# A perceiver block on one core: the last batch's numerators ahead of its run sums, and the second head's early batches in a PSUM bank of their own

## The chip, the cores and the metric

The kernel runs on one core of a Trainium2 chip. The metric is the time of one execution on the device in microseconds. TensorE (PE) multiplies, VectorE (DVE) and ScalarE (ACT) do the elementwise work, POOL (GpSimd) does a few reductions across partitions, SP issues most DMAs. The engines run side by side, each through its own queue in order, and wait for one another by counting semaphores (`wait_ge`, `then_inc`).

## What is computed

A block of three layers, each added to x: cross attention to a context, causal self attention, and a ternary-weight FFN. The change touches the cross attention alone:

```python
def _L0_xattn_ref(hidden_states, encoder_hidden_states, Wq, Wk, Wv, Wo, gq, gk):
    q = (hidden_states @ Wq).reshape(B, Sq, H, D)
    k = (encoder_hidden_states @ Wk).reshape(B, Skv, H, D)
    v = (encoder_hidden_states @ Wv).reshape(B, Skv, H, D)
    q = rmsnorm(q, gq)
    k = rmsnorm(k, gk)
    scores = jnp.einsum('bqhd,bkhd->bhqk', q, k) * scale
    attn = jax.nn.softmax(scores, axis=-1)
    out = jnp.einsum('bhqk,bkhd->bqhd', attn, v)
    return out.reshape(B, Sq, H * D) @ Wo
```

There are 8 batches of 64 queries, 1601 context rows of 256 channels, 16 heads of 128. All is float32.

## The kernel before

Every float32 product is three matmuls of rounded halves (`products`, lines 34 to 38: high by high, low by high, high by low). So each operand needs a high part, a cast on ScalarE (`high_...`), and then a low part, a subtraction on VectorE (`low_...`, line 42).

**The softmax.** The context of a batch is cut into 13 tiles of up to 128 rows; the 8 x 13 = 104 tiles go through one long loop. Of a tile u, TensorE makes the scores, VectorE scales them into a ring and takes the maximum off (`subtract_max`, line 1271), ScalarE takes the exponential (line 1900) and casts it into `p_hi` (line 1907), VectorE makes `p_lo` (`numerator_lo`), and TensorE multiplies `p` with the raw context rows (`weighted_context`). Values are not projected per row: the weighted sum of raw context rows is projected head by head afterwards. The denominators are kept by VectorE as a running sum over the tiles (`track_sum`, line 1305).

**The last batch** (tiles 91 to 103) is done in two parts so that its end is short. Tiles 91 to 98 form the first part, with the first maximum; tiles 99 (`second = LAST + PART`) to 103 (N - 1) the second, with the maximum that POOL reduces last (`fq_raw`). The first part's context (banks 4 to 7) is taken out by VectorE, multiplied with the factor between the two maxima (`rescale_context`, line 1287), and its sum likewise (`rescale_sums`, line 1281). That run sum is then split into `run_sum_hi` (ScalarE, `sum_hi`, line 1917) and `run_sum_lo` (VectorE, `sum_lo`), and TensorE adds it over the partitions with a matrix of ones into banks 6 and 7. The second part's denominators are summed in the same banks by the same matrix (`denominators`, lines 674 and 675). Tile 103 is done by `last_context`: first its denominators with the run sums' matmuls inside (lines 672 and 673), then the context products of half 0 (heads 0 to 7) and half 1. The second part's context lies in banks 0 to 3.

**Behind it** ScalarE makes the logarithm and exponential that give a first reciprocal (`last_guess`), VectorE refines it (`last_product`, `last_step`), adds the two parts of the context for four heads at a time (`add_parts(g)`, line 1351) and multiplies with the reciprocal (`divide_parts(g)`, line 1358). Batches 0 to 6 were stored before and are read back into `pc_raw`.

**The head loop.** For each head, `value` (line 753) multiplies wv with the weighted sums `pc` of all batches into one bank (`value_bank`), ScalarE casts that to `oT_hi` (line 2100), VectorE makes `oT_lo`, and `value_output` (line 772) adds oT times wo into the output bank 4 + m for m = 0 to 3. TensorE's order is value(0) for batches 0 to 6, value(0) for batch 7, value(1), then output of head 0, value(2), output of head 1, value(3), value(4), output of head 2, and so on. VectorE's order behind `oT_lo` of head h is `low_wv`, `low_pc`, `low_wo` of head h + 2; head 0 and 1 have parts of the last batch's division between. Head 0's value has bank 4; head 1's has bank 0; both orders are written out by hand. `part_steps` counts the part factors, the rescaled contexts and the added parts.

Of the kernel before, what the change touches and what calls it, by code (L numbers as in the profile page):

```python
# [14 lines left out]
BANK = 512  # L15
# [29 lines left out]
def perceiver_block(nc, x, ctx, ctxT, rest, restT, wq, wk, wkT, wv, wo, gq, gk, w_attn, b_qk, b_v, w_proj, b_proj,  # L45
# [24 lines left out]
    with ExitStack() as whole:  # L70
# [5 lines left out]
        def bank(i, n=1):  # L76
            return ps[:, i * BANK:(i + n) * BANK]
# [472 lines left out]
        def value_bank(head):  # L550
            return AV_BANK if head == 0 else (head + 1) % 2
# [6 lines left out]
        def pe_program(pe):  # L558
# [101 lines left out]
            def denominators(v):  # L660

                n = tiles[v][2]
                hi, lo = numerators(v)
                if v == LAST + PART:
                    pe.wait_ge(part_steps, 3)
                    pe.wait_ge(ones_done, 1)
                if v == N - 1:
                    pe.wait_ge(sum_split, 3)
                for half in range(2):
                    hh, dst = slice(half * BANK, (half + 1) * BANK), bank(PART_SUM_BANK + half)  # L670
                    if v == N - 1:
                        pe.matmul(dst, ones[:], run_sum_hi[:, hh], start=False, stop=False)
                        pe.matmul(dst, ones[:], run_sum_lo[:, hh], start=False, stop=False)
                    pe.matmul(dst, ones[0:n], hi[:, hh], start=v == LAST + PART, stop=False)
                    done = pe.matmul(dst, ones[0:n], lo[:, hh], start=False, stop=v == N - 1)
                    if v == N - 1:
                        done.then_inc(sum_spread, 1)
                return done

# [26 lines left out]
            def last_context():  # L706
# [7 lines left out]
                for half in range(2):  # L714
                    hh = slice(half * BANK, (half + 1) * BANK)
                    for c2 in range(KC):
                        cc = slice(c2 * P, (c2 + 1) * P)
                        done = products(pe, bank(PART_AV_BANK + c2 * 2 + half), c_hi[:, cc], c_lo[:, cc], hi[:, hh],
                                        lo[:, hh], False, True)
                    done.then_inc(av_mm, 1)  # L720

# [31 lines left out]
            def value(head, b0, b1):  # L753
# [3 lines left out]
                pe.wait_ge(pc_lo_done, heads_low(head) - (1 if b1 < B else 0))  # L757
                if head == 0:
                    pe.wait_ge(part_steps, KC + 2)
                elif head < 3:  # L760

                    pe.wait_ge(part_steps, KC + 2 + 2 * KC * head)
                else:
                    pe.wait_ge(oT_lo_done, head - 1)
# [7 lines left out]
            def value_output(m, heads):  # L772
# [3 lines left out]
                pe.wait_ge(wo_lo_done, heads[-1] + 1)  # L776
                if heads[0] == 0 and O_BANK + m >= PART_SUM_BANK:
# [10 lines left out]


            value(0, 0, B - 1)  # L790
            value(0, B - 1, B)
            value(1, 0, B)
# [259 lines left out]
        def dve_program(dve):  # L1052
# [293 lines left out]
            def add_parts(g):  # L1346
                cols, dst, kept = last_heads(g)
                dve.wait_ge(av_mm, KC * (N - 1) + g // 2 + 1)
# [134 lines left out]
            track_sum(second - 3)  # L1483
            track_sum(second - 2)
# [10 lines left out]
            track_sum(second - 1)  # L1495
            numerator_lo(second + 2)
            rescale_sums()
            subtract_max(second + 4)
            numerator_lo(second + 3)
            low_cn(second + 3)  # L1500
            low_cn(second + 4)
            sum_lo()
            numerator_lo(second + 4)
            rescale_context(0)
            for head in range(2):
                low_wv(head)
                low_wo(head)


# [29 lines left out]
            low_pc_early(0)  # L1539
            last_product(quarter[0], 0)  # L1540
            last_step(quarter[0], 1, 2)
            add_parts(0)
# [3 lines left out]
            low_pc_early(1)  # L1546
# [187 lines left out]
        def act_program(act):  # L1734
# [310 lines left out]
            sum_hi()  # L2045
# [44 lines left out]
            high_pc_early(0)  # L2090
            high_pc_early(1)
# [518 lines left out]
```

## Time and profile before

| | us |
|---|---|
| median of 3 runs | 1444.48 (1444.4 to 1444.61) |
| the profiled execution | 1445.53 |
| its span, first to last instruction | 1443.6 |
| granted TensorE clock, mean | 1.000 |
| instructions | 22391 |

How to read it: a timeline has one line per instruction or merged group, with start and length in us; the brackets behind it give the idle time of the engine before it and who ended that. The length of a matmul is its latency (0.39 us for 512 columns); matmuls overlap, so their rate is seen from start to start. Waits group the idle times by the waiting line and by what released it. Windows give the busy time of each engine in a stretch.

### The profile page before, as it was taken

How to read it: one execution, taken by the hardware profiler on the slowest of the kernel's cores; microseconds unless marked ns; L12 is line 12 of the kernel's file. 1: busy time of each engine (PE TensorE's matmuls, PEld its weight loads, DVE VectorE, ACT ScalarE, POOL GpSimd, SP SyncE). 2: the span in 40 equal slices, each digit the busy share in tenths (PEclk: the TensorE clock that was granted, in tenths of full speed). 3: DMA queues.
4: the chain of work that ended last, by engine and by line, in shares of the span. 5: the costliest groups of instructions: out<-in, count | busy, mean ns of one | idle time of the engine just before them, and what ended most of it. 6: DMA issues, size and time to landing. Idle time of an engine off the chain costs nothing.

```text
span 1443.6 us, 22391 instructions
## 1 busy us (share of the span) xinstructions
PE 1428.5 (99%) x6925; PEld 1176.1 (81%) x6925; DVE 1239.7 (86%) x1997; ACT 992.6 (69%) x3681; POOL 149.2 (10%) x114
## 2 busy tenths in 40 slices
PE   9999999999999999999999999999999999999999
PEld 7778888888888888888888888888887887888887
DVE  8756888999999999999999999998899899877644
ACT  5676777776777678677777776777676666656432
POOL 2210000002000200020002002000200210011342
PEclk9999999999999999999999999999999999999999
DMA  6542332322232233212321331122211034631000
GB/s 204 179 136 85 100 96 63 92 77 73 78 92 78 70 98 93 74 55 84 103 68 58 106 103 52 63 70 59 70 59 45 19 107 145 237 152 70 25 1 30
DMA packets 105622, 125.17 MB, mean 87 GB/s; under 512 B 10912, under 2 KB 80288, under 8 KB 104352
## 3 DMA queue, kind: packets, MB, share of 16 engines
q1 hardware_dynamic: 98208, 116.40, 26.0%
q10 hardware_dynamic: 7296, 7.34, 1.5%
q8 instruction: 56, 0.92, 0.2%
q14 instruction: 62, 0.51, 0.1%
HBM read 101.59 MB, written 22.12 MB: 86 GB/s over the span
## 4 chain that ended last, share of the span: by engine, by line
PE 81%; DVE 14%; issue 3%; ACT 2%; DMA 0%; POOL 0%; DVEq 0%; ACTq 0%
PE ps L36 25%; PE ps L38 24%; PE ps L37 24%; DVE ring L1271 3%; DVE p_lo L42 2%; PE ps L994 2%; PE ps L995 2%; PE ps L1013 1%; PE ps L1014 1%; DVE ring L1239 1%; ACT ps L1880 1%; DVE k_sum L1196 0%; ACT recip L1923 0%; DVE wq_lo L42 0%; DVE q_rstd L1151 0%
## 5 line engine op out<-in xcount | busy, mean ns | idle before, releaser
L1880 ACT ACTIVATE ps<-ps 128x128 f32<-128x128 f32 x1212 | 316.6, 261 | 118.9 <-PE ps L38 117.2
L36 PE MATMUL ps<-wk_hi,cT_hi 128*128 128x512 f32 x808 | 315.8, 391 | 1.4 <-ACT sq L1874 0.5
L38 PE MATMUL ps<-wk_hi,cT_lo 128*128 128x512 f32 x808 | 314.5, 389 | 0.0
L37 PE MATMUL ps<-wk_lo,cT_hi 128*128 128x512 f32 x808 | 314.4, 389 | 0.0
L1880 ACT ACTIVATION_READ_ACCUMULATOR ps<-ps 128x1 f32 x1212 | 224.5, 185 | 0.0
L36 PEld LDWEIGHTS ps<-wk_hi,cT_hi 128*128 128x128 f32 x808 | 151.7, 188 | 37.1 <-issue 3.4
L38 PEld LDWEIGHTS ps<-wk_hi,cT_lo 128*128 128x128 f32 x808 | 151.7, 188 | 31.7
L37 PEld LDWEIGHTS ps<-wk_lo,cT_hi 128*128 128x128 f32 x808 | 151.7, 188 | 31.1
L36 PE MATMUL ps<-fq_hi,cT_hi 128*128 128x512 f32 x416 | 161.9, 389 | 0.0
L38 PE MATMUL ps<-fq_hi,cT_lo 128*128 128x512 f32 x416 | 161.9, 389 | 0.0
L37 PE MATMUL ps<-fq_lo,cT_hi 128*128 128x512 f32 x416 | 161.8, 389 | 0.0
L36 PE MATMUL ps<-p_hi,cn_hi 128*128 128x512 f32 x400 | 156.0, 390 | 0.6 <-DVE p_lo L42 0.6
L37 PE MATMUL ps<-p_lo,cn_hi 128*128 128x512 f32 x400 | 155.7, 389 | 0.0
L38 PE MATMUL ps<-p_hi,cn_lo 128*128 128x512 f32 x400 | 155.6, 389 | 0.0
L1271 DVE TENSOR_TENSOR ring<-ring,col_max 128x1024 f32<-128x1024 f32 x99 | 143.7, 1455 | 1.4 <-POOL col_max L2270 1.4
L1239 DVE TENSOR_TENSOR ring<-ps,k_rstd 128x1024 f32<-128x1024 f32 x96 | 117.3, 1221 | 27.6 <-PE ps L38 25.0
L42 DVE TENSOR_TENSOR p_lo<-ring,p_hi 128x1024 fp32r<-128x1024 f32 x104 | 135.4, 1303 | 0.0
L1900 ACT ACTIVATE ring<-ring 128x1024 f32<-128x1024 f32 x104 | 109.4, 1052 | 37.8 <-DVE ring L1271 37.6
L2270 POOL PARTITION_ALL_REDUCE col_max<-run_max x8 | 26.6, 3322 | 975.5 <-DVE run_max L1262 975.5
L1907 ACT CAST p_hi<-ring 128x1024 fp32r<-128x1024 f32 x104 | 108.5, 1043 | 8.7 <-PE ps L38 8.7
L1262 DVE TENSOR_TENSOR run_max<-run_max,ring 128x1024 f32<-128x1024 f32 x88 | 107.8, 1225 | 3.0
L1305 DVE TENSOR_TENSOR run_sum<-run_sum,ring 128x1024 f32<-128x1024 f32 x83 | 101.3, 1221 | 2.9 <-ACT ring L1900 2.4
(253 smaller groups left out, 2626.9 us busy)
## 6 DMA issues: line engine op xcount, KB each, us to landing
cT_raw<-in_ctxT SPq DMA_DIRECT2D x96, 128.0 KB, 2.7
cn_raw<-in_ctx SPq DMA_DIRECT2D x96, 128.0 KB, 2.3
row_raw<-in_wgu SPq DMA_DIRECT2D x32, 256.0 KB, 2.8
w_raw<-in_wguT SPq DMA_DIRECT2D x32, 256.0 KB, 2.7
qk_scratch<-folded ACTq DMA_DIRECT2D x8, 896.0 KB, 4.2
fq_raw<-qk_scratch SPq DMA_DIRECT2D x14, 512.0 KB, 3.9
pc_scratch<-pc_out SPq DMA_DIRECT2D x7, 1024.0 KB, 4.2
pc_raw<-pc_scratch SPq DMA_DIRECT2D x8, 896.0 KB, 8.4
```

The costliest lines, as they stand in the source:

```text
L36: pe.matmul(dst, l_hi, r_hi, start=first, stop=False)
L37: pe.matmul(dst, l_hi, r_lo, start=False, stop=False)
L38: return pe.matmul(dst, l_lo, r_hi, start=False, stop=last)
L42: return dve.tensor_tensor(lo, src, hi.bitcast(F32), ALU.subtract)
L994: pe.matmul(bank(bk)[:, toks], wt[:, blk, k, ws], zT_hi[:, k, toks], start=k == 0, stop=False)
L1239: dve.tensor_tensor(dst, raw, rstd, ALU.mult).then_inc(scaled, 1)
L1262: dve.tensor_tensor(run_max[0:n], run_max[0:n], ring_slot(s), ALU.max).then_inc(maxed, 1)
L1271: dve.tensor_tensor(ring_slot(u), ring_slot(u), top_of[0:n], ALU.subtract).then_inc(shifted, 1)
L1305: dve.tensor_tensor(run_sum[0:n], run_sum[0:n], ring_slot(u), ALU.add).then_inc(summed, 1)
L1880: done = act.activation(head, head, ACT.Square, accum_out=k_sum[:, i, g * GH + h:g * GH + h + 1])
L1900: act.activation(ring_slot(u), ring_slot(u), ACT.Exp).then_inc(exped, 1)
L1907: act.copy(numerators(u)[0], ring_slot(u)).then_inc(p_hi_done, 1)
```

## The change

- VectorE: `track_sum` of tiles 96, 97 and 98 and the rescaling and low part of the run sum move behind subtractions and low parts of later tiles; the low part of tile 103 comes before them. `rescale_context(0)` comes before `sum_lo`. wv_lo and wo_lo of head 1 come behind the early `pc_lo` of head 0, the early `pc_lo` of head 1 ahead of `add_parts(0)`, and `add_parts(0)` ahead of the reciprocal's refinement.
- ScalarE: `sum_hi` moves behind the casts of the first three heads' weights and of head 0's early `pc`.
- TensorE: in `last_context` the run sums' four matmuls come behind the context products of half 0 (`first_part_sums`), no longer inside the denominators. value(1) is split into batches 0 to 6 and batch 7, as value(0) is, and the order is value(0) early, value(1) early, value(0) last, value(1) last.
- The bank of value(1) is 5 and no longer 0. Bank 5 is also the output bank of m = 1, so `value_output(1, [0])` waits for `oT_lo` of head 1.
- Waits on `part_steps` are added for the two values and for `add_parts`, and the waits on `pc_lo_done` of the values follow the new order.

```diff
--- before.py
+++ after.py
@@ -548,7 +548,7 @@
         QK_CHUNKS = [(m0, j) for m0 in (0, 2) for j in range(NQK)]
 
         def value_bank(head):
-            return AV_BANK if head == 0 else (head + 1) % 2
+            return AV_BANK + head if head < 2 else (head + 1) % 2
 
         PW = BANK // P
         HPB = SH // 4
@@ -664,18 +664,19 @@
                 if v == LAST + PART:
                     pe.wait_ge(part_steps, 3)
                     pe.wait_ge(ones_done, 1)
-                if v == N - 1:
-                    pe.wait_ge(sum_split, 3)
                 for half in range(2):
                     hh, dst = slice(half * BANK, (half + 1) * BANK), bank(PART_SUM_BANK + half)
-                    if v == N - 1:
-                        pe.matmul(dst, ones[:], run_sum_hi[:, hh], start=False, stop=False)
-                        pe.matmul(dst, ones[:], run_sum_lo[:, hh], start=False, stop=False)
                     pe.matmul(dst, ones[0:n], hi[:, hh], start=v == LAST + PART, stop=False)
-                    done = pe.matmul(dst, ones[0:n], lo[:, hh], start=False, stop=v == N - 1)
-                    if v == N - 1:
-                        done.then_inc(sum_spread, 1)
+                    done = pe.matmul(dst, ones[0:n], lo[:, hh], start=False, stop=False)
                 return done
+
+            def first_part_sums():
+
+                pe.wait_ge(sum_split, 3)
+                for half in range(2):
+                    hh, dst = slice(half * BANK, (half + 1) * BANK), bank(PART_SUM_BANK + half)
+                    pe.matmul(dst, ones[:], run_sum_hi[:, hh], start=False, stop=False)
+                    pe.matmul(dst, ones[:], run_sum_lo[:, hh], start=False, stop=True).then_inc(sum_spread, 1)
 
             def weighted_context(v, c2):
                 b, t, n = tiles[v]
@@ -718,6 +719,8 @@
                         done = products(pe, bank(PART_AV_BANK + c2 * 2 + half), c_hi[:, cc], c_lo[:, cc], hi[:, hh],
                                         lo[:, hh], False, True)
                     done.then_inc(av_mm, 1)
+                    if half == 0:
+                        first_part_sums()
 
 
             BEHIND_BANK = {0: ((), (), (), ()), 2: ((), (), (0,), (1,)), 4: ((), (0,), (1, 2), (3,))}
@@ -754,13 +757,16 @@
 
                 i, bk = head % NH3, value_bank(head)
                 pe.wait_ge(wv_lo_done, head + 1)
-                pe.wait_ge(pc_lo_done, heads_low(head) - (1 if b1 < B else 0))
-                if head == 0:
+                if head < 2:
+
+                    pe.wait_ge(pc_lo_done, KC * (head + 1) if b1 < B else 2 * KC + head + 1)
                     pe.wait_ge(part_steps, KC + 2)
                 elif head < 3:
 
+                    pe.wait_ge(pc_lo_done, heads_low(head))
                     pe.wait_ge(part_steps, KC + 2 + 2 * KC * head)
                 else:
+                    pe.wait_ge(pc_lo_done, heads_low(head))
                     pe.wait_ge(oT_lo_done, head - 1)
                 for k in range(KC):
                     sums_hi, sums_lo = (pc[:, b0:b1].rearrange("p b q -> p (b q)") for pc in (pc_hi[i][:, k], pc_lo[:, i, k]))
@@ -774,6 +780,8 @@
                 cols = slice(m * P, (m + 1) * P)
                 pe.wait_ge(oT_lo_done, heads[-1] + 1)
                 pe.wait_ge(wo_lo_done, heads[-1] + 1)
+                if heads[0] == 0 and m == 1:
+                    pe.wait_ge(oT_lo_done, 2)
                 if heads[0] == 0 and O_BANK + m >= PART_SUM_BANK:
 
                     pe.wait_ge(sum_refined, 2 * (B - 1) + 3 + O_BANK + m - PART_SUM_BANK)
@@ -788,8 +796,9 @@
 
 
             value(0, 0, B - 1)
+            value(1, 0, B - 1)
             value(0, B - 1, B)
-            value(1, 0, B)
+            value(1, B - 1, B)
             for head in range(H - NH3):
                 for m in range(MT):
                     value_output(m, [head])
@@ -1345,6 +1354,7 @@
 
             def add_parts(g):
                 cols, dst, kept = last_heads(g)
+                dve.wait_ge(part_steps, KC + 2)
                 dve.wait_ge(av_mm, KC * (N - 1) + g // 2 + 1)
                 for c2 in range(KC):
                     part = bank(PART_AV_BANK + 2 * c2 + g // 2)[:, g % 2 * width:(g % 2 + 1) * width]
@@ -1480,8 +1490,6 @@
             numerator_lo(second - 3)
             subtract_max(second - 1)
             numerator_lo(second - 2)
-            track_sum(second - 3)
-            track_sum(second - 2)
             subtract_max(second)
             numerator_lo(second - 1)
             subtract_max(second + 1)
@@ -1492,21 +1500,18 @@
             numerator_lo(second + 1)
             low_cn(second + 2)
             subtract_max(second + 3)
-            track_sum(second - 1)
             numerator_lo(second + 2)
-            rescale_sums()
             subtract_max(second + 4)
+            track_sum(second - 3)
             numerator_lo(second + 3)
             low_cn(second + 3)
             low_cn(second + 4)
+            track_sum(second - 2)
+            numerator_lo(second + 4)
+            track_sum(second - 1)
+            rescale_sums()
+            rescale_context(0)
             sum_lo()
-            numerator_lo(second + 4)
-            rescale_context(0)
-            for head in range(2):
-                low_wv(head)
-                low_wo(head)
-
-
             def low_pc(head):
                 g, h, i = head // GH, head % GH, head % NH3
                 qs = slice(h * TQ, (h + 1) * TQ)
@@ -1536,14 +1541,16 @@
                 low_part(dve, lo[:, k], wa_raw[n][:, k], hi[:, k]).then_inc(wa_lo_done, 1)
 
             quarter, half_1 = [slice(g * width, (g + 1) * width) for g in range(2)], slice(2 * width, HQ)
-            low_pc_early(0)
+            for head in range(2):
+                low_wv(head)
+                low_wo(head)
+                low_pc_early(head)
+            add_parts(0)
             last_product(quarter[0], 0)
             last_step(quarter[0], 1, 2)
-            add_parts(0)
             divide_parts(0)
             add_parts(1)
             low_pc_last(0)
-            low_pc_early(1)
             low_pc_last(1)
             add_parts(2)
             for head in range(H):
@@ -2042,7 +2049,6 @@
             numerator_hi(second + 3)
             high_cn(second + 4)
             exponential(second + 4)
-            sum_hi()
             numerator_hi(second + 4)
             for head in range(NH3):
                 high_wv(head)
@@ -2088,6 +2094,7 @@
                 act.copy(wa_split[n][0][:, k], wa_raw[n][:, k]).then_inc(wa_hi_done, 1)
 
             high_pc_early(0)
+            sum_hi()
             high_pc_early(1)
             last_guess(0)
             last_guess(1)
```

## Rows read from the trace of the kernel before

**Rows 1.** The page's busy times and their shares of the span.

```profile
PE 1428.5 (99%) x6925; PEld 1176.1 (81%) x6925; DVE 1239.7 (86%) x1997; ACT 992.6 (69%) x3681; POOL 149.2 (10%) x114
```

**Rows 2.** TensorE's waits, 1184 to 1300: total us, times, longest.

```profile
PE ps L36 <- DVE p_lo L42: 2.1, 2, 1.7
PE ps L36 <- issue: 1.9, 3, 0.8
```

**Rows 3.** Windows: length, busy us (instructions) by engine, granted clock, DMA share, GB/s.

```profile
1184.00:1218.00 34.00, 31.87 (x138) 25.39 (x137) 33.51 (x37) 22.81 (x32) 4.13 (x1) 1.00 0.62 201
1235.00:1278.00 43.00, 43.00 (x192) 35.60 (x191) 35.36 (x61) 27.77 (x55) 1.58 (x4) 1.00 0.56 195
```

**Rows 4.** Timeline of TensorE, 1193 to 1199: start, length, instruction [idle before].

```profile
1193.09 0.39 PE L38 MATMUL ps<-p_hi,cx_lo 128*128 128x512 f32 x1
1195.19 0.50 PE L36 MATMUL ps<-p_hi,cx_hi 128*128 128x512 f32 x1 [1.72 <-DVE p_lo L42]
...
1198.60 0.50 PE L36 MATMUL ps<-p_hi,cx_hi 128*128 128x512 f32 x1 [0.37 <-DVE p_lo L42]
```

**Rows 5.** Timeline of VectorE, 1190 to 1194: the two sums and what follows.

```profile
1190.33 2.54 DVE L1305 TENSOR_TENSOR run_sum<-run_sum,ring 128x1024 f32<-128x1024 f32 x2
1192.79 1.22 DVE L1271 TENSOR_TENSOR ring<-ring,fq_raw 128x1024 f32<-128x1024 f32 x1
```

**Rows 6.** Timeline of POOL, 1184 to 1240: its one operation there.

```profile
1185.39 4.13 POOL L2283 PARTITION_ALL_REDUCE fq_raw<-run_max  x1 [43.47 <-DVE run_max L1262]
```

**Rows 7.** Timeline of ScalarE, three of its casts between 1190 and 1222.

```profile
1190.39 1.05 ACT L1907 CAST p_hi<-ring 128x1024 fp32r<-128x1024 f32 x1
...
1218.92 0.50 ACT L2078 CAST pc_hi<-pc_raw 128x128 fp32r<-128x128 f32 x2 [1.32 <-DVE pc_raw L1358]
1220.72 0.59 ACT L2100 CAST oT_hi<-ps 128x512 fp32r<-128x512 f32 x1 [1.30 <-PE ps L38]
```

**Rows 8.** Timeline of VectorE, 1210 to 1220.

```profile
1210.03 1.23 DVE L42 TENSOR_TENSOR run_sum_lo<-run_sum,run_sum_hi 128x1024 fp32r<-128x1024 f32 x1 [0.26 <-ACT run_sum_hi L1917]
...
1214.38 0.42 DVE L42 TENSOR_TENSOR wv_lo<-wv_raw,wv_hi 128x256 fp32r<-128x256 f32 x1
...
1215.32 1.16 DVE L42 TENSOR_TENSOR pc_lo<-pc_raw,pc_hi 128x448 fp32r<-128x448 f32 x2
1216.49 0.43 DVE L1325 TENSOR_TENSOR run_sum<-ps,recip 128x256 f32<-128x256 f32 x1
...
1217.41 0.76 DVE L1351 TENSOR_TENSOR pc_raw<-ps,pc_out 128x256 f32<-128x256 f32 x2
1218.20 0.69 DVE L1358 TENSOR_TENSOR pc_raw<-pc_raw,recip 128x512 f32<-128x512 f32 x1
1218.81 0.74 DVE L1351 TENSOR_TENSOR pc_raw<-ps,pc_out 128x256 f32<-128x256 f32 x2
1219.47 1.55 DVE L42 TENSOR_TENSOR pc_lo<-pc_raw,pc_hi 128x128 fp32r<-128x128 f32 x4
```

**Rows 9.** Timeline of TensorE, 1219 to 1233.

```profile
1219.86 0.27 PE L36 MATMUL ps<-pc_hi,wv_hi 128*128 128x64 f32 x1 [0.67 <-issue]
...
1222.57 0.39 PE L36 MATMUL ps<-wo_hi,oT_hi 128*128 128x512 f32 x1
...
1225.06 0.39 PE L38 MATMUL ps<-wo_hi,oT_lo 128*128 128x512 f32 x1
...
1232.06 0.47 PE L36 MATMUL ps<-pc_hi,wv_hi 128*128 128x512 f32 x1 [0.82 <-issue]
```

**Rows 10.** Timeline of VectorE, 1221 to 1227: low parts of heads 0 and 1.

```profile
1221.61 0.68 DVE L42 TENSOR_TENSOR oT_lo<-ps,oT_hi 128x512 fp32r<-128x512 f32 x1
...
1225.94 0.68 DVE L42 TENSOR_TENSOR oT_lo<-ps,oT_hi 128x512 fp32r<-128x512 f32 x1
```

**Rows 11.** Timeline of TensorE: transposes at the start and in full work.

```profile
1.77 3.68 PE L569 MATMUL ps<-ident 128*128 128x128 f32 x16 [1.77 <-POOL ones_col L2228]
...
19.49 0.60 PE L638 MATMUL ps<-ident,q_n 128*128 128x128 f32 x4
```

## The prediction, made before the kernel ran

> **What bounds the kernel now.** I read the page's busy line first: TensorE is busy 99% of the span [rows 1], so a change can gain or lose only where TensorE stands idle. Then TensorE's waits over 1184 to 1300 us [rows 2]: 2.1 us on `p_lo` from VectorE and 1.9 us that the profile puts down to "issue", 4.0 of the few idle microseconds of the whole kernel. The windows [rows 3] say whose they are: from 1184 to 1218 VectorE is busy 33.51 of 34.00 us while TensorE has 31.87; from 1235 to 1278 TensorE is busy 43.00 of 43.00 and VectorE 35.36. So up to about 1235 VectorE's queue sets the pace and TensorE's idle time is only where that shows; behind it TensorE sets it. **A gain counts only if VectorE's list up to there gets shorter or is used better; a loss counts in full if TensorE reaches the saturated stretch later.** The mark I follow is the start of the value projection of head 4, in the kernel before at 1232.06 us [rows 9], the last stall of this stretch. Whatever TensorE does after it is a full queue in both kernels, so its shift is the shift of the end.
>
> **Part 1, the end of the softmax: subtractions and low parts first, sums behind.** Numbers are of tiles; 99 is `second`, 103 the last. Matmuls of 512 columns start 0.227 us apart in full work (1222.57 to 1225.06, eleven steps [rows 9]); I count a gap from start to start less that, which is some 0.15 more than the idle time printed, as that counts from the modelled end. So TensorE stands 1.87 us ahead of the context product of tile 98 (1193.09 to 1195.19) and 0.53 us ahead of tile 99's (next start 1198.60, the twelfth of tile 98 started 1195.19 + 0.11 for a slow first + 11 x 0.23) [rows 4]. In VectorE's queue the two `track_sum` of tiles 96 and 97 lie ahead, at 1190.33; subtract_max(99) starts at 1192.79 behind them [rows 5]: 2.46 us. Moved back, the five operations subtract 99, low part 98, subtract 100, factor_log, low part 99 run 2.46 us earlier. Is each fed? POOL's reduction, whose fq_raw subtract_max(99) waits for, ends at 1189.52 [rows 6], before 1190.33; ScalarE's cast for tile 98 runs 1190.39 to 1191.44 [rows 7], just ahead of the low part at 1191.47. TensorE could then start tile 98 at 1195.19 - 2.46 = 1192.73, but is busy until 1193.32: that stall is gone. It would want tile 99 at 1193.32 + 12 x 0.227 = 1196.04 and gets it at 1198.60 - 2.46 = 1196.14: 0.1 remains, and 0.1 for the slow first. With 12 + 4 matmuls a tile (3.63 us) it asks for tile 100 at 1199.9; VectorE has that low part some 0.4 us ahead, and for 101 to 103 by more, since the sum of tile 98 and the rescaling no longer lie between. So TensorE comes to tile 103 at about 1199.9 + 3 x 3.63 = 1210.8; before, from 1198.60, that sum gives 1213.2: **2.4 us ahead, locally**.
>
> **Part 2, where the sums now fall.** VectorE's list is a full queue, so the order inside it doesn't change what it has done by its end. Low part `pc_lo` of head 0, first batches, started at 1215.32. Ahead of it lay everything that lies ahead of it now, plus wv_lo and wo_lo of head 1 (1214.38 to 1215.32, 0.94 us) and an idle 0.26 ahead of sum_lo at 1210.03 [rows 8]. New start: 1215.32 - 0.94 - 0.26 = 1214.1. The 0.26 was a wait on ScalarE's cast of the run sums, a cast of the shape that takes 1.05 [rows 7]. In the change rescale_context(0), an operation of the same shape as those of 1.22 [rows 5, 8], lies between rescale_sums and sum_lo and covers it, and ScalarE does the weight casts ahead of the cast instead of behind: without that cover the 0.26 comes back. If sum_lo ends 0.94 + 0.1 before, at about 1213.2, the four run-sum matmuls behind the numerators and half 0 (10 matmuls from 1210.8: 1213.1) wait 0.1 to 0.2. TensorE is then through with tile 103 at about 1213.3 + 0.1 + 10 x 0.227 = 1215.7, against 1213.2 + 20 x 0.227 = 1217.8.
>
> **Part 3, from there to head 0's low part.** VectorE, in the new order: pc_lo early of head 0, 1.08 (two take 1.16 and the next operation starts 0.08 before their end, as everywhere in [rows 8]): 1215.2; wv_lo, wo_lo of head 1, 0.94; pc_lo early of head 1, 1.08: 1217.2; add_parts(0), 0.66 (1218.81 to 1219.47): 1217.9; last_product and last_step, 0.92 (1216.49 to 1217.41): 1218.8; divide_parts(0) from there; ScalarE's two casts come 0.72 after its start as in 1218.20 to 1218.92 [rows 7, 8]. VectorE does add_parts(1) meanwhile (0.61 + 0.66), so low_pc_last(0) starts at 1220.1 against 1219.47: +0.6. Before, VectorE did pc_lo early of head 1 behind that point; now it is ahead of it. The second head's early batches (bank 5) do give TensorE 1.2 us of work at 1217.3, but two waits stay: 1216.9 to 1217.3, and 1218.6 to 1220.4, until `pc_lo` of the last batch is there. The product of head 0's last batch starts 1220.4 against 1219.86 [rows 9]; ScalarE's oT_hi(0) follows 0.86 behind it (1220.72), at 1221.3, and takes 0.59; VectorE's oT_lo(0) starts at about **1221.9, against 1221.61** [rows 10]. So all that was won is gone here: head 0's output product starts 1222.6, before 1222.57. Splitting value(1) costs six more small matmuls (0.65 us), in time that was idle anyway.
>
> **Part 4, the wait that is new.** Head 1's values now lie in bank 5, which is also the bank of output tile m = 1. So value_output(1, [0]) waits for oT_lo of head 1, and behind it in TensorE's queue stands everything else: m = 1 to 3 of head 0, value(2), and so on. VectorE has between oT_lo(0) and oT_lo(1) its add_parts(3), two last_product, wv_lo, pc_lo, wo_lo of head 2: 1221.61 to 1225.94 in the rows, 4.33 us without a gap [rows 10]. None of that moves. So oT_lo(1) starts at 1221.9 + 4.33 = 1226.3 and ends 0.68 later; TensorE goes on at 1227.0. It has only three matmuls to fill (1222.6 to 1223.4): **a stall of 3.6 us**, where it did twelve matmuls from 1222.57 to 1225.29 before [rows 9]. From 1227.0: nine matmuls and a slow first 2.15, value(2) 1.36, output of head 1 2.72, value(3) 1.36: value(4) can start at 1234.6. Its operands: oT_hi(2) follows value(2) (1230.5) and VectorE has nothing else then: cast 0.6, oT_lo 0.7, wv_lo 0.4, pc_lo some 1.2 (1.16 for two of nearly that size) [rows 7, 8, 10] and the latencies between, so pc_lo(4) is there near 1233.6, and the stall of 0.97 us ahead of value(4) (0.82 printed) is gone. Shift of the mark: 1234.6 - (1232.06 + 0.08) = **+2.4 us**, and from there TensorE is full in both. ScalarE and the loads that SP queues behind the shifted numerators (the second group of `pc_raw`, earlier by the same shift) feed nobody who waits. The three new waits besides (value heads 0 and 1 on `part_steps`, add_parts on `part_steps`) are met long before: rescale_context(0) lies before sum_lo.
>
> **The sum.** 1443.6 + 2.4 = 1446.0 for the span; 1445.53 + 2.4 = 1447.9 for the profiled execution, which is 1.05 above the median of the three runs; against that median 1444.48 + 2.4 = **1446.9 us** (0.17% slower). Bounds: the new wait costs no less than nothing (then value(2) is bound by pc_lo(2) as before and the mark moves by VectorE's 0.3: +0.2 to +0.3); and if VectorE can't use its idle time, the stall ahead of value(4) stays 0.97: +3.4. I take the worked value, since each operation in it has its own row.
>
> **The clock.** After the longest idle stretch of the rows here, 1.87 us, the granted clock stays at 1.00 (2.4 GHz) [rows 3, 4]. The new stall is twice as long and comes after 6 us in which TensorE was idle for a third or more. What half speed would cost shows at the kernel's start: 16 transposes of 128x128 took 3.68 us, at about 0.23 each, where four take 0.60 in full work, the later ones at some 0.11 [rows 11]. The Trainium skill, page "TensorE: Matmul & The Clock Gate", section "Part 1: The HAM clock gate", has the array's clock fall to 1.2 GHz once the engine has been idle; by that rule the stall would be followed by slow matmuls, and the sum would be that of the first rival.
>
> **Rivals.** (1) *Slower*: the clock falls in or after the stall at 1223 to 1227. From the point where it does, a 512-column matmul costs some 0.2 us more. For: the gap is new and long. Against: no gap in these rows has done it. The price lies between nothing and half speed from the stall to the mark (1227.0 to 1234.6, 7.6 us lost); the nearest row is the slow first group, 3.68 us of work at half speed, which is 1.8 lost [rows 11]. I take 2: 1446.9 + 2 = 1448.9. (2) *No change at all*: the new wait is covered, because VectorE gets to oT_lo(1) sooner than the rows say: the mark moves with oT_lo(0) alone, 1444.48 + 0.3 = 1444.8. Against: the 4.33 us are one unbroken list. (3) *Faster*: the 2.4 us of part 1 survive, which needs VectorE to drop work, and it drops only 0.26 of idle time: 1444.48 - 2.4 = 1442.1. (4) *The change does not do what it says*: ScalarE's cast of 98 or 99 slips and the 1.87 stays in part. Since VectorE's list rules later, this costs at most 0.2: 1447.1, inside the forecast's own range.
>
> **How the numbers follow.** Forecast with rival 4: 0.75, 1446.9, own range 1446.0 to 1448.2; rival 1: 0.14; rival 2: 0.08; rival 3: 0.03. A measurement can tell about 0.2% from no change, which is 2.9 us, to 1447.4. Of the 0.75 I put 0.15 above that line (the sum needs to be short by 0.5 us only), all of rival 1, rival 2 none: slower 0.29, same 0.68, faster 0.03. The range leaves out rivals 2 and 3 (0.11) and the upper part of rival 1 (some 0.06): 1445.0 to 1449.2.
>
> **What would show it.** In the changed kernel's TensorE waits: no 1.7 on `p_lo`; a stall of 3.6 us ahead of the output product's fourth matmul, ended by VectorE's oT_lo; no wait ahead of value(4). In VectorE's timeline: nothing idle up to oT_lo(0), then some 1 us idle ahead of oT_lo(2). I am wrong in part 2 or 3 if oT_lo(0) starts off 1221.9 by more than 0.5 us, in part 4 if oT_lo(1) isn't 4.3 us behind it, and on the clock if the granted clock of 1223 to 1240 is below 1.00 or matmuls there stand over 0.23 apart.

## The result, and the profile after

The changed kernel takes **1449.78 us** in the median of 6 runs (1448.65 to 1450.82), the kernel before beside it 1444.78 (6 runs, 1444.4 to 1445.71): ratio 1.0033, 95% interval 1.0023 to 1.0043. It is slower by 5.0 us, where 1446.9 in a range to 1449.2 was forecast. The profiled execution took 1448.65 us.

The page of the changed kernel, its span, the busy times and the granted clock of TensorE in 40 slices:

```profile
span 1446.9 us, 22407 instructions
...
PE 1430.0 (99%) x6931; PEld 1177.2 (81%) x6931; DVE 1239.3 (86%) x1997; ACT 992.5 (69%) x3681; POOL 149.2 (10%) x114
...
PEclk9999999999999999999999999999999998999999
```

The busy times hardly differ from [rows 1]; one slice of the granted clock is at 8. So the windows of the changed kernel for TensorE (length, busy us, matmuls, granted clock, DMA share, GB/s):

```profile
1184.00:1215.00 31.00, 30.84 (x134) 1.00 0.63 212
1215.00:1219.00 4.00, 2.26 (x10) 1.00 0.00 0
1219.00:1222.00 3.00, 2.75 (x13) 0.61 0.46 137
1222.00:1226.00 4.00, 1.23 (x4) 0.50 0.10 29
1226.00:1230.00 4.00, 4.00 (x10) 0.51 0.32 99
1230.00:1240.00 10.00, 10.00 (x46) 1.00 0.86 299
```

From 1219 to 1230 the clock is at about half: 1.2 GHz and no longer 2.4. TensorE's waits, 1184 to 1300 (total us, times, longest), answer to [rows 2]:

```profile
PE ps L36 <- DVE oT_lo L42: 2.8, 1, 2.8
PE ps L36 <- issue: 1.9, 2, 1.6
PE ps L36 <- DVE yT_lo L42: 0.7, 1, 0.7
```

The wait on `p_lo` is gone and one on `oT_lo` is new, both as forecast. TensorE's timeline, against [rows 4, 9]:

```profile
1216.09 0.44 PE L36 MATMUL ps<-pc_hi,wv_hi 128*128 128x448 f32 x1 [0.29 <-issue]
...
1219.13 0.27 PE L36 MATMUL ps<-pc_hi,wv_hi 128*128 128x64 f32 x1 [1.58 <-issue]
...
1219.46 0.28 PE L36 MATMUL ps<-pc_hi,wv_hi 128*128 128x64 f32 x1
1219.57 0.33 PE L37 MATMUL ps<-pc_lo,wv_hi 128*128 128x64 f32 x1
1219.71 0.40 PE L38 MATMUL ps<-pc_hi,wv_lo 128*128 128x64 f32 x1
...
1222.54 0.63 PE L38 MATMUL ps<-wo_hi,oT_lo 128*128 128x512 f32 x1
1225.94 0.77 PE L36 MATMUL ps<-wo_hi,oT_hi 128*128 128x512 f32 x1 [2.77 <-DVE oT_lo L42]
1226.50 0.63 PE L37 MATMUL ps<-wo_lo,oT_hi 128*128 128x512 f32 x1
...
1229.91 0.40 PE L36 MATMUL ps<-pc_hi,wv_hi 128*128 128x512 f32 x1
...
1235.40 0.39 PE L36 MATMUL ps<-pc_hi,wv_hi 128*128 128x512 f32 x1
```

Three things stand in it. No idle time is printed up to 1216.09. The twelve 64-column matmuls start at 1219.13 after 1.6 us of idle time; their steps are 0.11 up to 1219.57 and then 0.21: the clock fell **there**, ahead of the long stall. And after that stall the nine output matmuls run at 0.43 us, until 1229.9. Counted as in the prediction, the stall is 3.2 us (1222.54 to 1225.94 less 0.23), against 3.6: the slower matmuls ahead of it take up the rest, and from the first output matmul to the fourth it is 4.4 us in both. VectorE, against [rows 8, 10]:

```profile
1212.82 1.15 DVE L42 TENSOR_TENSOR pc_lo<-pc_raw,pc_hi 128x448 fp32r<-128x448 f32 x2
...
1217.47 0.69 DVE L1368 TENSOR_TENSOR pc_raw<-pc_raw,recip 128x512 f32<-128x512 f32 x1
...
1218.75 0.48 DVE L42 TENSOR_TENSOR pc_lo<-pc_raw,pc_hi 128x128 fp32r<-128x128 f32 x2
...
1220.77 0.69 DVE L42 TENSOR_TENSOR oT_lo<-ps,oT_hi 128x512 fp32r<-128x512 f32 x1 [0.87 <-ACT oT_hi L2107]
...
1225.11 0.68 DVE L42 TENSOR_TENSOR oT_lo<-ps,oT_hi 128x512 fp32r<-128x512 f32 x1
...
1232.12 0.69 DVE L42 TENSOR_TENSOR oT_lo<-ps,oT_hi 128x512 fp32r<-128x512 f32 x1 [3.13 <-ACT oT_hi L2107]
```

One line of POOL and one of ScalarE, against [rows 6, 7]:

```profile
1184.08 4.12 POOL L2290 PARTITION_ALL_REDUCE fq_raw<-run_max  x1 [43.47 <-DVE run_max L1271]
```

```profile
1231.51 0.59 ACT L2107 CAST oT_hi<-ps 128x512 fp32r<-128x512 f32 x1 [7.38 <-PE ps L38]
```

POOL's last reduction starts at 1184.08, at 1185.39 in the kernel before, and ahead of it both run the same code; in the runs below it starts between 1183.98 and 1185.75. So I read every trace **from that reduction to the end**: 1443.6 - 1185.39 = 258.2 us before, 1446.9 - 1184.08 = 262.8 after, +4.6. From the start of value(4) to the end it is 211.5 in both (1443.6 - 1232.06; 1446.9 - 1235.40), so the mark of the prediction holds.

### The profile page after: what moved, and what is told of

It reads as the page before. It is cut to its first block, busy times and chain, and to the rows that moved or that the text cites. A ratio compares the mean times of both kernels' runs of the same rounds, so it can differ in the third digit from the quotient of the medians.

```text
span 1446.9 us, 22407 instructions
## 1 busy us (share of the span) xinstructions
PE 1430.0 (99%) x6931; PEld 1177.2 (81%) x6931; DVE 1239.3 (86%) x1997; ACT 992.5 (69%) x3681; POOL 149.2 (10%) x114
## 4 chain that ended last, share of the span: by engine, by line
PE 79%; DVE 15%; issue 3%; ACT 2%; POOL 0%; DMA 0%; DVEq 0%; ACTq 0%
PE ps L36 24%; PE ps L37 24%; PE ps L38 24%; DVE ring L1280 4%; DVE p_lo L42 2%; PE ps L1003 2%; PE ps L1004 2%; PE ps L1022 1%; PE ps L1023 1%; DVE ring L1248 1%; ACT ps L1887 1%; DVE wq_lo L42 1%; DVE k_sum L1205 0%; ACT recip L1930 0%; DVE q_rstd L1160 0%
## 5 line engine op out<-in xcount | busy, mean ns | idle before, releaser
L1248 DVE TENSOR_TENSOR ring<-ps,k_rstd 128x1024 f32<-128x1024 f32 x96 | 117.2, 1221 | 27.6 <-PE ps L38 25.0
L1314 DVE TENSOR_TENSOR run_sum<-run_sum,ring 128x1024 f32<-128x1024 f32 x83 | 101.3, 1220 | 2.8 <-ACT ring L1907 2.4
```

The lines of the kernel that those rows point to most:

```text
L1248: dve.tensor_tensor(dst, raw, rstd, ALU.mult).then_inc(scaled, 1)
L1314: dve.tensor_tensor(run_sum[0:n], run_sum[0:n], ring_slot(u), ALU.add).then_inc(summed, 1)
```

## The experiments

All are told in one table, then one by one. "To the end" is the profiled execution from POOL's last reduction to its last instruction; "clock" is the mean granted clock in the runs. The kernel before had 1444.89 to 1445.04 in the medians beside them.

| kernel | median us | ratio, 95% interval | to the end | clock of its runs |
|---|---|---|---|---|
| before | 1444.9 | | 258.2 | 0.999 to 1.000 |
| the change | 1449.78 | 1.0033 (1.0023 to 1.0043) | 262.8 | 0.996 |
| e1_bank_alone | 1448.95 | 1.0029 (1.0019 to 1.0040) | 262.0 | 0.996 to 0.999 |
| e14_bank_fill | 1447.09 | 1.0013 (1.0004 to 1.0023) | 261.6 | 0.999 to 1.000 |
| e2_order_alone | 1445.02 | 1.0001 (0.9992 to 1.0010) | 259.2 | 0.998 to 1.000 |
| e7_bank0 | 1445.48 | 1.0003 (0.9994 to 1.0013) | 259.5 | 0.998 to 0.999 |
| e4_fill_early | 1449.70 | 1.0035 (1.0022 to 1.0048) | 263.6 | 0.996 to 0.998 |
| e5_fill_stall | 1449.20 | 1.0031 (1.0019 to 1.0042) | 262.8 | 0.997 to 0.999 |
| e3_fill_both | 1448.51 | 1.0022 (1.0012 to 1.0031) | 261.8 | 0.999 to 1.000 |
| e10_fill_three | 1447.13 | 1.0017 (1.0008 to 1.0026) | 260.7 | 1.000 |
| e6_low1_first | 1447.14 | 1.0015 (1.0006 to 1.0024) | 260.3 | 0.997 to 0.998 |
| e12_low1_fill | 1445.47 | 1.0004 (0.9995 to 1.0013) | 258.7 | 1.000 |
| e8_best | 1442.91 | 0.9985 (0.9976 to 0.9994) | 256.1 | 0.998 to 1.000 |
| e9_best_oldorder | 1444.65 | 0.9998 (0.9988 to 1.0007) | 258.8 | 0.999 to 1.000 |
| e11_value4_later | 1443.13 | 0.9985 (0.9976 to 0.9994) | 256.9 | 0.998 to 1.000 |
| e13_value4_fill | 1442.00 | 0.9980 (0.9971 to 0.9988) | 255.4 | 1.000 |

### TensorE kept busy where it stood idle

The theory: 2.4 us are the wait for bank 5, the rest is the clock, which falls when TensorE stands idle. The rival: the clock falls for another reason, or costs nothing. The products added are written to a bank that is free and then overwritten; nobody reads them.

**e3_fill_both**, in the changed kernel:

```diff
             value(0, 0, B - 1)
+            for _ in range(8):
+                pe.matmul(bank(value_bank(1)), ones[:], run_sum_hi[:, 0:BANK], start=True, stop=True)
             value(1, 0, B - 1)
...
                 if heads[0] == 0 and m == 1:
+                    pe.wait_ge(part_steps, KC + 2 + 2 * KC)
+                    for _ in range(14):
+                        pe.matmul(bank(2), ones[:], run_sum_hi[:, 0:BANK], start=True, stop=True)
                     pe.wait_ge(oT_lo_done, 2)
```

> The changed kernel, with TensorE kept busy by products that nobody reads: 8 of 512 columns ahead of value(1) early (1.8 us) and 14 ahead of the fourth output matmul (3.2 us), both in time that it stands idle. My theory: 2.4 us of the loss are the wait for oT_lo of head 1, the rest is the lower granted clock that follows the idle stretches. Then the clock reads 1.00 over 1218 to 1232, the low part of head 1 still ends the wait, and the time is before + 2.4 = 1447.2. Rival: the clock falls for another reason than idleness (or costs nothing): still 0.5 in that stretch and 1449.8.

Measured 1448.51, but its ten runs are two groups: four at a clock of 1.000 took 1446.94 to 1447.54, median 1447.24; six at 0.999 took 1448.45 to 1449.07. The profiled one is of the second kind. Its fourteen products:

```profile
1223.43 4.96 PE L786 MATMUL ps<-run_sum_hi,ones 128*128 128x512 f32 x14
```

At 0.227 each they would take 3.2 us; at the lower clock they took 5.0 and overran the wait they were to fill: the output's fourth matmul came 42.9 us behind the reduction, though `oT_lo` of head 1 was there at 41.6. Where the clock stayed up, the expected number came out.

**e4_fill_early** has only the first eight, **e5_fill_stall** only the fourteen.

> Only the 8 products ahead of value(1) early, so that TensorE is busy from 1215.6 to 1219 where it was idle for 1.75 us; the stall of 3.4 us at 1222 stays. If the idle 1.75 us with the short matmuls behind it took the clock down at 1219.6 and the long stall would not do so by itself: clock 1.00, 1447.2. If the stall does it by itself: clock 1.00 until about 1223, 0.5 behind the stall, nine or more matmuls at 0.43: 1449 to 1450.

> Only the 14 products in the long stall; the idle stretch ahead of value(0) for the last batch stays. The clock falls at 1219.6 as before, by the theory that idleness ahead of it does this; with TensorE busy from 1221.5 on it is back at 1.00 sooner, partly inside the stall: 1447.2 to 1448.5. If only the long stall mattered: clock 1.00 throughout and 1447.2.

e4: 1449.70. The windows of e4 (as above) say why it won nothing:

```profile
1215.00:1219.00 4.00, 4.00 (x20) 1.00 0.00 0
1219.00:1222.00 3.00, 2.54 (x18) 1.00 0.21 69
1222.00:1226.00 4.00, 1.37 (x3) 0.61 0.31 80
1226.00:1230.00 4.00, 3.04 (x7) 0.50 0.12 17
1230.00:1240.00 10.00, 10.00 (x39) 0.84 0.93 324
```

The clock no longer falls at 1219.6, but at about 1223, and stays down until 1233. So the second answer of the expectation: the idle time ahead of value(0) for the last batch took it down first, and without that the next idle stretch does. e5: 1449.20 against 1447.2 to 1448.5 expected, a miss: the clock fell at 1220, ahead of the filled place, and the filling overran as in e3.

**e10_fill_three** is e3 with three more products behind value(1) for the last batch (`pe.wait_ge(part_steps, KC + 2 + 2 * KC)` and three matmuls into bank 2), in the 0.7 us that were left idle.

> The changed kernel with TensorE kept busy in three places by products that nobody reads: 8 ahead of value(1) early, 3 behind value(1) for the last batch (new against e3_fill_both), 14 in the stall. e3_fill_both's runs fell into two groups, 1447.2 at a clock of 1.000 and 1448.6 at 0.999, where the clock fell at 1223 and the filling itself overran. With the 0.7 us filled too, theory: all runs near 1447.2 and 1.000. If the group at 0.999 stays as large, the short 64-column matmuls are enough to take the clock down.

All ten runs at 1.000, median **1447.13**. TensorE's timeline there:

```profile
1220.88 0.93 PE L809 MATMUL ps<-run_sum_hi,ones 128*128 128x512 f32 x3
1221.78 0.50 PE L36 MATMUL ps<-wo_hi,oT_hi 128*128 128x512 f32 x1
1222.12 0.39 PE L37 MATMUL ps<-wo_lo,oT_hi 128*128 128x512 f32 x1
...
1222.58 3.37 PE L786 MATMUL ps<-run_sum_hi,ones 128*128 128x512 f32 x14
1226.11 0.50 PE L36 MATMUL ps<-wo_hi,oT_hi 128*128 128x512 f32 x1 [0.17 <-DVE oT_lo L42]
1226.45 0.40 PE L37 MATMUL ps<-wo_lo,oT_hi 128*128 128x512 f32 x1
```

Fourteen products in 3.37 us, then the output goes on at 0.23 a step. With the clock up the change costs +2.2 us in the median and 260.7 - 258.2 = +2.5 to the end: the forecast sum of +2.4. The other 2.65 us of the median (1449.78 - 1447.13) are the clock. Trace against trace it is 2.1 (262.8 - 260.7), and 1.8 of these are the nine matmuls behind the stall, at 0.43 instead of 0.23; the profiled run of the change is the fastest of its six, and no trace shows where the others lose the half microsecond more. That idle time takes it down is shown here, since nothing but products in idle time was added. The 64-column matmuls are still there, so they alone do not do it.

### One part of the change alone

**e1_bank_alone**, in the kernel before: head 1 in bank 5, with the waits that this needs.

```diff
-            return AV_BANK if head == 0 else (head + 1) % 2
+            return AV_BANK + head if head < 2 else (head + 1) % 2
...
-                if head == 0:
+                if head < 2:
                     pe.wait_ge(part_steps, KC + 2)
...
+                if heads[0] == 0 and m == 1:
+                    pe.wait_ge(oT_lo_done, 2)
```

> The kernel before with one thing of the change: head 1's values in bank 5 (still one product group, still behind value(0)), so output m = 1 of head 0 waits for oT_lo of head 1. VectorE's order is the old one. My theory: the wait alone costs 2.1 us (the fourth output matmul starts at 1226.7, the mark value(4) at 1234.3 against 1232.1), plus up to 2 if the clock falls behind it: 1446.9, or 1449 with the clock down. Rival, the loss comes from the reordered sums: 1444.8.

1448.95, with the clock down in every run: six at 0.999 have a median of 1448.6, two at 0.996 took 1450.1. The trace is of the first kind. Three rows of its TensorE:

```profile
1226.03 0.47 PE L36 MATMUL ps<-wo_hi,oT_hi 128*128 128x512 f32 x1 [3.31 <-DVE oT_lo L42]
...
1226.62 0.63 PE L38 MATMUL ps<-wo_hi,oT_lo 128*128 128x512 f32 x1
...
1230.44 0.40 PE L36 MATMUL ps<-pc_hi,wv_hi 128*128 128x512 f32 x1
```

Here the clock falls at 1226.5, as the first matmuls behind the stall run, and is back before 1230. **e14_bank_fill** is e1 with the fourteen products in the stall.

> e1_bank_alone (only head 1's bank changed) with 14 products that nobody reads in the stall. There the clock fell at 1226, at the end of the stall, and the time was 1448.95. If the stall is the cause of that fall, it reads 1.000 and only the wait's own 2.1 us stay: 1446.9. If the fall has another cause: 1449.

1447.09; eight of ten runs at 1.000, their median 1447.05. So the wait by itself costs 2.0 us against the 1445.04 beside it, where 2.1 was worked out in the expectation, and the clock 1.9 more. Two runs still show 0.999 (1447.61 and 1448.14): in the profiled one the clock fell at 1220.7, ahead of the stall, behind 0.7 and 0.45 us of idle time that the kernel before has too.

**e2_order_alone**: the kernel before with the change's order of sums (VectorE up to sum_lo, ScalarE's `sum_hi`, `first_part_sums`), nothing of the rest.

> Only the end of the softmax as in the change (track_sum, rescaling and run sums behind the later tiles, the run sums' matmuls behind half 0); VectorE's order behind sum_lo, the banks and value(1) as before. My theory: VectorE's list is full up to value(4), so the 2.4 us that TensorE wins ahead of tile 103 come back as idle time behind it, and the end moves by the 0.26 us of VectorE's idle time at most: 1444.6 to 1444.9, clock 1.00. Rival: the reordered sums are worth what they free: 1442.4; or they take part in the loss: 1446 or more.

1445.02, no difference in the medians, but the clock is mixed into this: five runs at 0.998 have a median of 1445.95, four at 0.999 one of 1444.71, and the only one at 1.000 took 1444.07. So without the clock the order may be worth up to 0.8 us, which one run doesn't settle, but not the rival's 2.4. TensorE's timeline shows where the 2.4 us went:

```profile
1216.05 0.44 PE L36 MATMUL ps<-pc_hi,wv_hi 128*128 128x448 f32 x1 [0.43 <-issue]
...
1219.22 0.27 PE L36 MATMUL ps<-pc_hi,wv_hi 128*128 128x64 f32 x1 [1.72 <-issue]
1219.32 0.30 PE L37 MATMUL ps<-pc_lo,wv_hi 128*128 128x64 f32 x1
1219.43 0.40 PE L38 MATMUL ps<-pc_hi,wv_lo 128*128 128x64 f32 x1
1219.65 0.40 PE L36 MATMUL ps<-pc_hi,wv_hi 128*128 128x64 f32 x1
```

No `p_lo` stall, but 0.4 and 1.7 us idle ahead of value(0), and there the clock fell to 1.2 GHz at 1219.4. This cost less than in the changed kernel, since TensorE was ahead of VectorE's list: the profiled run, one of the five at 0.998, is 1 us longer to the end than the kernel before.

**e7_bank0**: the changed kernel with `value_bank(1)` back at 0, value(1) whole and behind value(0), and no wait on `oT_lo` of head 1.

> The changed kernel with the bank part undone: value(1) whole, behind value(0), in bank 0, no wait for oT_lo of head 1; sums and VectorE's order stay. Without the clock the mark moves by 0.3: 1445.1. But TensorE then stands idle for 3.5 us ahead of value(0) for the last batch; if idleness takes the clock down, it falls near 1219 and the matmuls behind run at 0.43 instead of 0.23, some ten to fifteen of them: 1447 to 1448. Clock 1.00 and 1445.1 would say that idleness of this length is no cause.

1445.48, between the two answers: below the 1447 expected with the clock down, although it was down. It fell at 1218 and was back at 1225. The row of TensorE at the end of the idle stretch in which it fell:

```profile
1219.03 0.39 PE L36 MATMUL ps<-pc_hi,wv_hi 128*128 128x64 f32 x1 [3.34 <-issue]
```

The size expected was wrong: I had charged each slow matmul in full, but where the bank doesn't hold TensorE back, it has time in hand until value(4), and most of the slow matmuls lie in it. Undoing the bank, and the split of value(1) with it, takes back 4.3 of the 5.0 us.

### The wait shortened

**e6_low1_first**: the changed kernel with `oT_lo` of head 1 moved on VectorE ahead of wv_lo, pc_lo and wo_lo of head 2.

```diff
+                if head != 1:
...
                 if head == 0:
                     add_parts(3)
                     last_product(quarter[1], 0)
                     last_product(half_1, 1)
+                    dve.wait_ge(oT_hi_done, 2)
+                    low_part(dve, oT_lo[:, 1], bank(value_bank(1)), oT_hi[:, 1]).then_inc(oT_lo_done, 1)
```

> The changed kernel with one move on VectorE: the low part of head 1 (oT_lo) ahead of wv_lo, pc_lo, wo_lo of head 2 instead of behind them. The wait for bank 5 then ends 2.15 us sooner. By the theory the mark value(4), 51.3 us behind the last maximum's reduction in the changed kernel and 46.7 before, comes to 46.5 if the clock stays up; the idle 1.75 us ahead of value(0) for the last batch is still there, so the clock should still fall at 1219.6 and cost up to 2: 1444.6 to 1447. Rival (the wait costs nothing of its own): 1449.8.

> e6_low1_first (oT_lo of head 1 early) with 8 products that nobody reads ahead of value(1) early and 3 behind value(1) for the last batch. If its 2.1 us of loss at the mark were all clock, they go: clock 1.00, mark at 46.5, 1444.6. If part of it is the order: 1446 to 1447 at clock 1.00.

e6: 1447.14, the clock down in every run, mark value(4) at 48.8. **e12_low1_fill** is e6 with eight and three products as in e10: 1445.47, 1.000 in every run, mark at 47.2. One move on VectorE halves the loss, and with the clock up nearly all is gone. The mark is 0.7 later than I had worked out. I had taken it from VectorE's list; but TensorE still stands 1.3 us (printed) ahead of the fourth output matmul, which starts 39.6 behind the reduction, and its own queue from there to value(4) takes 7.6.

### A version faster than both

**e8_best** starts from e2's order of sums and takes work out of VectorE's list ahead of value(4). Of the first two heads' weights only low_wv(0) stays ahead of the last batch's division, and two add_parts and one wo_lo go behind value(4)'s operands. The main lines:

```diff
-            return AV_BANK if head == 0 else (head + 1) % 2
+            return AV_BANK if head == 0 else 0 if head % 2 else 2
...
-            for head in range(2):
-                low_wv(head)
-                low_wo(head)
+            low_wv(0)
...
             low_pc_early(0)
+            dve.wait_ge(part_steps, KC + 2)
+            add_parts(0)
             last_product(quarter[0], 0)
             last_step(quarter[0], 1, 2)
-            add_parts(0)
             divide_parts(0)
             add_parts(1)
             low_pc_last(0)
+            low_wv(1)
             low_pc_early(1)
             low_pc_last(1)
-            add_parts(2)
+            low_wo(0)
...
                 if head == 0:
-                    add_parts(3)
...
-                    low_wo(head + 2)
+                    low_wo(head + 1)
...
+                if head == 3:
+                    last_step(half_1, 4, 6)
+                    add_parts(2)
+                    divide_parts(2)
+                if head == 4:
+                    add_parts(3)
```

> A version made by the theory that VectorE's list up to pc_lo of head 4 sets the time: sums as in the change; behind sum_lo only what the last batch needs (pc_lo, add_parts(0), reciprocal, division), wo_lo one head later throughout, values of heads 1, 2, 3 in banks 0, 2, 0, so that add_parts(2) and (3) move behind head 3. That takes two add_parts (1.3 us), wo_lo (0.6 us) out of the list ahead of the mark, besides 0.26 of idle time: the mark moves by -2.2, 1442.6, clock 1.00. Rival, TensorE sets this stretch: nothing is won, 1444.9.

1442.91; to the end 256.1, -2.1 as worked out. **e9_best_oldorder** is the same on the old order of sums.

> The version that was faster (e8_best), with the end of the softmax as in the kernel before: sums ahead of the later subtractions, run sums inside the last denominators. If VectorE's list sets the mark, the order of the sums is worth its 0.26 us of idle time: 1443.2 against 1442.9, clock 1.00. Rival: in a version whose list behind is short, TensorE's 2.4 us of lead ahead of tile 103 count after all: 1444 or more.

1444.65: the rival was right, and my "0.26 us" was wrong here. One row of VectorE in e9 and its counterpart in e8:

```profile
1212.57 1.16 DVE L42 TENSOR_TENSOR pc_lo<-pc_raw,pc_hi 128x448 fp32r<-128x448 f32 x2
1215.37 0.76 DVE L1351 TENSOR_TENSOR pc_raw<-ps,pc_out 128x256 f32<-128x256 f32 x2 [1.64 <-PE ps L38]
```

```profile
1213.37 1.16 DVE L42 TENSOR_TENSOR pc_lo<-pc_raw,pc_hi 128x448 fp32r<-128x448 f32 x2
1214.44 0.74 DVE L1354 TENSOR_TENSOR pc_raw<-ps,pc_out 128x256 f32<-128x256 f32 x2
```

In e9 VectorE waits 1.64 us for TensorE's products of half 0, which come too late. So the change's order of sums is worth 1.7 us in the medians, once VectorE's list behind it no longer hides it (2.3 among the runs at a clock of 1.000, eight of each: 1442.44 and 1444.70). The shorter list needs the order as much: by itself, in e9, it wins nothing over the kernel before, just as the order by itself in e2 does. Only together do they give e8's 2.0 us.

**e11_value4_later** computes value(4) behind the output of head 2 (`(3,) if head == 1 else (4, 5) if head == 2`). **e13_value4_fill** adds to that four unread products ahead of value(0) for the last batch and four ahead of value(1).

> The faster version (e8_best) with value(4) behind the output of head 2 instead of ahead of it, so that TensorE has twelve matmuls in hand when it would wait for pc_lo of head 4. The stall of 0.5 us (0.39 printed, the slow first with it) is gone: 1442.4, clock 1.00. Rival: the wait comes back behind head 2: 1442.9.

> e11_value4_later with 4 products that nobody reads ahead of value(0) for the last batch and 4 ahead of value(1), in the 1.0 and 0.9 us that TensorE stands idle there. In e11_value4_later the clock fell in 6 of 11 runs (at 0.998 or 0.999, median 1443.6) and not in 5 (median 1441.7). If idleness is the cause, all runs now read 1.000 and the median is 1441.7. If the two groups remain: 1443, and the clock has another cause here.

e11: 1443.13 against 1442.4 expected, no better than e8; but at 1.000 its five runs have a median of 1441.7, and at 0.998 to 0.999 its six one of 1443.6. e13: all eleven at 1.000, **1442.0** in the median, -3.0 us against before. Its only wait of TensorE between 1184 and 1300:

```profile
PE ps L36 <- DVE yT_lo L42: 0.7, 1, 0.7
```

## Why the prediction was wrong

- **What bounds the stretch**: right for the kernel before. The 2.4 us that the new order of sums wins do not reach the end in e2, and the 211.5 us behind the mark did not move. In the changed kernel VectorE's list sets the time only up to `oT_lo` of head 1; behind it TensorE does, and VectorE waits. In e9 the list itself waits for TensorE.
- **Part 1**: right. No `p_lo` stall; the products of tile 98 follow those of tile 97 without one, and TensorE came to tile 103 at 1209.49, 25.4 us behind the reduction as forecast (1210.8).
- **Part 2**: right in size. pc_lo of head 0 was forecast at 1214.1, that is 28.7 us behind the reduction; it started at 1212.82, 28.7 behind it.
- **Part 3**: right in time, and one sign missed. oT_lo of head 0 was forecast 36.5 behind the reduction and came at 36.7; the 0.2 are the small matmuls of value(0), slowed by the clock (36.5 in e3 and e10). But VectorE was to have nothing idle up to oT_lo(0), and it idled 0.87 us there. The prediction's own times say so: low_pc_last(0) at 1220.1 and some 1.1 us of work behind it end near 1221.2, ahead of the 1221.9.
- **Part 4**: right. oT_lo of head 1 started 4.34 us behind that of head 0, against 4.33; VectorE then idled 3.1 us ahead of oT_lo(2), where I had said some 1 us, since TensorE was slow (1.25 in e10); no wait ahead of value(4). The sum of parts 1 to 4, +2.4, is e10's +2.2 (+2.5 to the end).
- **The clock: this step failed.** The sum has nothing for it. I put "the clock falls" at 0.14, because the 1.87 us at 1193 had not done it in [rows 3, 4]. It fell in all six runs. That row was weak ground: that gap lies between stretches of full work, with TensorE busy 31.87 of 34 us. Behind 1215 the change strings idle stretches together, 0.4, 1.8, 0.3 and 3.0 us, with short matmuls between, and the fall at 1219.6 has only the first two of these ahead of it; from 1219 to 1226 TensorE was busy 3.98 of 7 us, much of it at half speed. I had named this ("idle for a third or more") and drawn no chance from it. The Trainium skill's page "TensorE: Matmul & The Clock Gate", in its "Part 1", has the clock follow the engine's recent activity. The trace agrees: 0.50 behind the idle time, and 1.00 throughout in e10, where that is filled.
- **Its price**: rival 1 took 2 us from the slow first group of [rows 11], for 1448.9. Trace against trace the clock cost 2.1, but that this is near is in part luck: the granted clock over the first 5 us reads 1.00, so that group does not show what half speed costs. The nine matmuls behind the stall do, at 0.2 us more each. The fall came earlier than I had placed it, at 1219.6 and not behind the stall; what it slowed ahead of the stall cost only some 0.2, since TensorE had to wait there anyway. In the medians the clock cost 2.65, so that rival's forecast would have missed by 0.9.

## What to carry to other kernels

Moving work on an engine that isn't the bound only moves its idle time; look at what the bounding engine's list holds up to the point where the bound changes. Here the shorter list alone (e9) and the moved sums alone (e2) each won nothing in the medians, and both together (e8) 2.0 us. A buffer that is free sooner may be one that is wanted sooner: bank 5 gave head 1 its values early, and made the whole output queue wait for VectorE to empty it (2.0 us by itself). On TensorE, price idle stretches that follow one another as a risk to the clock as well as time; here that doubled the loss.

## What the runs showed of the hardware

- The clock fell after stretches that were idle in parts, not only after one long gap: in e2 at 1219.4, after 0.4 and 1.7 us idle with 1.3 us of matmuls between. A gap of the same 1.7 us within full work, at 1193 to 1195, is in before, e1 and e9, and no clock fell there. I had expected one gap's length to decide.
- It varies from run to run in the same kernel: it fell in six of eleven runs of e11 and stayed up in four of ten of e3. The kernel before is no exception: 29 of its 107 runs beside the experiments read 0.999, with no clear loss (in e3's set 1444.95 against 1444.78, in e13's 1444.80 against 1445.04). A profile is one draw of this.
- Unread products in idle time keep it up (e10, e12, e13: 31 runs, all at 1.000), and where it is down already they cost time themselves (e3: 14 products, 5.0 us). What exactly the chip looks at was not tried.
